# Down rows gathered into a staging place and copied for each block, row stores on ScalarE's queue, nine casts a head

### What is the reference?

```python
def reference(x, Wq, Wk, Wv, Wo, gate_w, expert_bias, shared_gate_w, shared_up_w,
              shared_down_w, experts_gate_up, experts_down):      # names shortened
    xn = _layernorm(x)
    # attention: 16 heads of 128, ALiBi bias, causal
    q = (xn @ Wq.T).reshape(b, s, H, DH)          # k and v alike
    scores = jnp.einsum('bqhd,bkhd->bhqk', q, k) / math.sqrt(DH)
    attn = softmax(jnp.clip(scores, -1024.0, 1024.0) + alibi_mask)
    z = jnp.einsum('bhqk,bkhd->bqhd', attn, v)
    out = jnp.einsum('bqhd,ohd->bqo', z, Wo.reshape(d, H, DH))
    # mixture: 16 experts of 1024, 2 a token, and a shared one
    scores = jax.nn.sigmoid(xn @ gate_w)
    _, selected = jax.lax.top_k(scores + expert_bias[None, :], 2)
    top_scores = top_scores / (top_scores.sum(-1, keepdims=True) + 1e-20)
    shared = _silu(xn @ shared_gate_w) * (xn @ shared_up_w) @ shared_down_w
    for e in range(16):
        g, u = jnp.split(xn @ experts_gate_up[e], 2, axis=-1)
        routed = routed + comb[:, e:e + 1] * (_silu(g) * u @ experts_down[e])
    return x + out * _silu(shared + routed)
```

### What does the change do?

Down rows are gathered into two new places, `stg0` and `stg1`, once per change of expert, and copied to `wdn` for every block: half 0 by ScalarE, half 1 by VectorE. A half's gather waits for the copy of the block before instead of for TensorE's matmuls, and the matmuls wait for the copy. Half 0 is gathered ahead of the gate-up quarters, half 1 behind them. The first block's down rows are gathered after the attention stage. Because the staging places lie over `wo0` to `wo3` and `wo8` to `wo11`, twelve instead of four tiles of the output weights are cast in DRAM and loaded after the last copies, ahead of the shared down weights. The casts are 9 instead of 10 a head, every third instead of every fourth unit in the shared part, and two a block until block 13 instead of 10. The stores of the normalized rows are issued by ScalarE instead of SyncE.

```diff
@@ -226,9 +226,9 @@
 for _i in range(NU):
     _k, _h, _g = UN[_i]
     if _k in "KVQ":
-        N_CAST[_i] = (_i in (17, 19)) if _h == 0 else (_i % 2 == 1)
+        N_CAST[_i] = (_i in (17, 19)) if _h == 0 else (_i % 20 in range(1, 18, 2))
     else:
-        N_CAST[_i] = (_i - S0) % 4 == 1
+        N_CAST[_i] = (_i - S0) % 3 == 1
 
 
 def _expert_by(b):
@@ -264,7 +264,7 @@
     y_s = nc.dram_tensor("y_s", [NB * 128, 2048], F32)
     egu_b = nc.dram_tensor("egu_b", [E * 512, 8192], BF16)
     edn_b = nc.dram_tensor("edn_b", [E * 256, 8192], BF16)
-    wo_b = nc.dram_tensor("wo_b", [4, 128, 2048], BF16)
+    wo_b = nc.dram_tensor("wo_b", [12, 128, 2048], BF16)
     sdw_b = nc.dram_tensor("sdw_b", [8, 128, 2048], BF16)
 
     def sem(name):
@@ -354,6 +354,9 @@
         with ExitStack() as pa:
             wdn = sb(pa, "wdn", [128, 2, 8, 1024], BF16)
             wgu = sb(pa, "wgu", [128, 4, 8, 1024], BF16)
+
+            with ExitStack() as pb:
+                stg0 = sb(pb, "stg0", [128, 8, 1024], BF16)
             wo = [sb(pa, f"wo{i}", [128, 2048], BF16) for i in range(4)]
             with ExitStack() as pb:
                 sil = sb(pb, "sil", [128, 4, 512], F32)
@@ -368,7 +371,10 @@
                 hT = sb(pb, "hT", [128, 8, 128], BF16)
                 y_sb = sb(pb, "y", [128, 2048], F32)
             x3 = sb(pa, "x3", [128, 2, 2048], F32)
-            wo += [sb(pa, f"wo{i}", [128, 2048], BF16) for i in range(7, 12)]
+            wo += [sb(pa, "wo7", [128, 2048], BF16)]
+            with ExitStack() as pb:
+                stg1 = sb(pb, "stg1", [128, 8, 1024], BF16)
+            wo += [sb(pa, f"wo{i}", [128, 2048], BF16) for i in range(8, 12)]
 
         with ExitStack() as pa:
             y1 = sb(pa, "y1", [128, 2, 2048], F32)
@@ -378,7 +384,7 @@
             zg = sb(pa, "zg", [128, 2, 2048], BF16)
             zT = sb(pa, "zT", [128, 2, 16, 128], BF16)
 
-    xf = (xfa, xfb)
+    xf, stg = (xfa, xfb), (stg0, stg1)
 
 
     s_eps, s_id, s_c0, s_c = sem("eps_in"), sem("identity_in"), sem("mask_in"), sem("route_const_in")
@@ -403,6 +409,7 @@
     s_gu, s_dn = [sem(f"gu_in{i}") for i in range(4)], [sem(f"dn_in{i}") for i in range(2)]
     pe_gu, a_th, v_t, v_h = sem("gu_mm"), sem("tanh"), sem("silu2"), sem("h")
     pe_tr, v_hT, a_hT, pe_dn = sem("h_tr"), sem("hT_v"), sem("hT_a"), sem("dn_mm")
+    a_cp, v_cp = sem("dn_copied0"), sem("dn_copied1")
     a_y, v_y, s_yst = sem("y_a"), sem("y_v"), [sem("y_st0"), sem("y_st1")]
     s_pre, s_wo, s_wob, s_sd, s_zg = sem("out_w_cast"), sem("wo_in"), sem("wo_late_in"), sem("sdw_in"), [sem("zg_in0"), sem("zg_in1")]
     pe_zt, a_zT, v_zT = sem("z_tr"), sem("zT_a"), sem("zT_v")
@@ -447,8 +454,6 @@
             e.wait_ge(a_ap, n + 1)
             if n + 4 < 32:
                 load_x(n + 4)
-            if n < 16:
-                e.dma_start(out=xn_tm.ap()[n * 128:(n + 1) * 128], in_=xnb[:, n % 2, :]).then_inc(s_xn[n % 2], 16)
         ln_left(e)
 
         def load_bias(h):
@@ -502,6 +507,12 @@
             store_y(b, 0)
             store_y(b, 1)
 
+        e.wait_ge(s_pre, 16 * 20)
+        for i, (done, cs) in enumerate(((a_cp, range(0, 4)), (v_cp, range(8, 12)))):
+            e.wait_ge(done, NB)
+            for j, c in enumerate(cs):
+                e.dma_start(out=wo[c][:, :], in_=wo_b.ap()[4 * i + j]).then_inc(s_wob, 16)
+
 
         def load_z(t):
             if t >= 2:
@@ -515,13 +526,12 @@
 
         for i in range(4):
             e.wait_ge(s_zst[i], 16 * 16)
-        e.wait_ge(s_pre, 16 * 12)
         e.wait_ge(pe_gu, 4 * (NB - 1) + 2)
         e.dma_start(out=sdw[:, :, :], in_=sdw_b.ap().rearrange("c p s -> p c s")).then_inc(s_sd, 16)
         e.wait_ge(pe_gu, 4 * NB)
         load_z(0)
         for c in range(4):
-            e.dma_start(out=wo[12 + c][:, :], in_=wo_b.ap()[c]).then_inc(s_wob, 16)
+            e.dma_start(out=wo[12 + c][:, :], in_=wo_b.ap()[8 + c]).then_inc(s_wob, 16)
         load_z(1)
         store_y(NB - 1, 0)
         store_y(NB - 1, 1)
@@ -570,13 +580,21 @@
 
         last_gu, last_dn = e.to_reg(E * 512 - 1), e.to_reg(E * 256 - 1)
 
+        known = [-1]
+
+        def cast_by(b):
+
+            ex = _expert_by(b)
+            assert done[0] >= 12 * (ex + 1)
+            for i in range(known[0] + 1, ex + 1):
+                e.wait_ge(s_pc[i % 4], 16 * 12 * (i // 4 + 1))
+            known[0] = max(known[0], ex)
+            return ex
+
         def gather_gu(b, q):
             if b > 0:
                 e.wait_ge(pe_gu, 4 * (b - 1) + q + 1)
-            ex = _expert_by(b)
-            assert done[0] >= 12 * (ex + 1)
-            if q == 0 and (b == 0 or ex > _expert_by(b - 1)):
-                e.wait_ge(s_pc[ex % 4], 16 * 12 * (ex // 4 + 1))
+            ex = cast_by(b)
             e.indirect_dma_start(
                 out=wgu[:, q, :, :].rearrange("p c n -> p (c n)"), out_offset=None,
                 in_=egu_b.ap()[0:512 * (ex + 1)],
@@ -585,10 +603,10 @@
 
         def gather_dn(b, q):
             if b > 0:
-                e.wait_ge(pe_dn, 2 * (b - 1) + q + 1)
-            ex = _expert_by(b)
+                e.wait_ge(v_cp if q else a_cp, b)
+            ex = cast_by(b)
             e.indirect_dma_start(
-                out=wdn[:, q, :, :].rearrange("p c n -> p (c n)"), out_offset=None,
+                out=stg[q][:, :, :].rearrange("p c n -> p (c n)"), out_offset=None,
                 in_=edn_b.ap()[0:256 * (ex + 1)],
                 in_offset=bass.IndirectOffsetOnAxis(ap=didx[:, b, q:q + 1], axis=0),
                 bounds_check=last_dn, oob_is_err=False).then_inc(s_dn[q], 16)
@@ -633,8 +651,6 @@
                 e.wait_ge(s_tok, 16)
                 e.wait_ge(pe_av, HEAD0[15])
                 gather_x(0)
-                for q in range(2):
-                    gather_dn(0, q)
 
         e.wait_ge(pe_u, NU)
         for q in range(4):
@@ -649,27 +665,30 @@
         e.wait_ge(v_u, FREED[NU - 1][1])
         for i in range(4):
             e.wait_ge(s_zst[i], 16 * 16)
+        for q in range(2):
+            gather_dn(0, q)
         loaded = 0
         for b in range(NB):
             if b + 1 < NB:
+                gather_dn(b + 1, 0)
                 for q in range(4):
                     gather_gu(b + 1, q)
                 if b + 2 < NB:
                     gather_x(b + 2)
-                for q in range(2):
-                    gather_dn(b + 1, q)
-            for i in range(2 if b < 11 else 1):
+                gather_dn(b + 1, 1)
+            for i in range(2 if b < 14 else 1):
                 cast()
-            if b >= 18 and b % 2 == 0 and loaded < 12:
-                load_wo(loaded)
+            if b >= 18 and b % 4 == 0 and loaded < 4:
+                load_wo(4 + loaded)
                 loaded += 1
-            if 24 <= b < 36:
-
-                c = b - 24
+            if 22 <= b < 42:
+
+                c = b - 22
                 if c < 8:
                     e.dma_start(out=sdw_b.ap()[c], in_=dr["sdw"].ap()[c]).then_inc(s_pre, 16)
                 else:
-                    e.dma_start(out=wo_b.ap()[c - 8], in_=dr["wo"].ap()[4 + c]).then_inc(s_pre, 16)
+                    w = c - 8 if c < 12 else c - 4
+                    e.dma_start(out=wo_b.ap()[c - 8], in_=dr["wo"].ap()[w]).then_inc(s_pre, 16)
         e.wait_ge(pe_dn, 2 * NB)
         for i in range(2):
             e.wait_ge(s_yst[i], 16 * NB)
@@ -839,7 +858,7 @@
         def down(b, hf, fcs):
             for fc in fcs:
                 if fc == 0:
-                    e.wait_ge(s_dn[hf], 16 * (b + 1))
+                    e.wait_ge(v_cp if hf else a_cp, b + 1)
                     if b > 0:
                         e.wait_ge(a_y, 2 * (b - 1) + hf + 1)
                         e.wait_ge(v_y, 2 * (b - 1) + hf + 1)
@@ -895,8 +914,8 @@
         z_tr(0)
         e.wait_ge(s_sd, 16)
         shared_down(0)
-        e.wait_ge(s_wo, 16 * 12)
-        e.wait_ge(s_wob, 16 * 4)
+        e.wait_ge(s_wo, 16 * 4)
+        e.wait_ge(s_wob, 16 * 12)
         for t in range(16):
             if t > 0:
                 e.wait_ge(v_o1, 4 * t)
@@ -1199,11 +1218,20 @@
                 e.wait_ge(pe_dn, 2 * b)
             e.tensor_copy(out=hT[:, 0:4, :], in_=trb[0][:, 0:4, :]).then_inc(v_hT, 1)
 
+        def dn_in(b):
+
+            e.wait_ge(s_dn[1], 16 * (b + 1))
+            if b > 0:
+                e.wait_ge(pe_dn, 2 * b)
+            e.tensor_copy(out=wdn[:, 1, :, :], in_=stg[1][:, :, :]).then_inc(v_cp, 1)
+
         x_out(0)
+        e.wait_ge(s_sca, 16 * 32)
         for b in range(NB):
             hidden(b, 0)
             h_out(b)
             hidden(b, 1)
+            dn_in(b)
             if b + 1 < NB:
                 x_out(b + 1)
             y_out(b, 0)
@@ -1289,6 +1317,9 @@
             ln_out(n)
             if n >= 1:
                 ln_evac(n - 1)
+            if n < 16:
+                e.wait_ge(a_ap, n + 1)
+                e.dma_start(out=xn_tm.ap()[n * 128:(n + 1) * 128], in_=xnb[:, n % 2, :]).then_inc(s_xn[n % 2], 16)
```

(12 more changed lines are left out.)

### Where does the old version spend its time?

One profiled execution on the slowest core, in us unless ns is written; L12 is line 12 of the kernel. 1 busy time (PEld: TensorE's weight loads), 2 busy tenths in 40 slices (PEclk: granted clock), 3 DMA queues, 4 the chain that ended last, 5 costly groups with the idle time before them and its releaser, 6 DMA issues.

```text
span 3887.9 us, 72137 instructions; the slowest of 8 cores (3845.4 to 3887.9 us)
## 1 busy us (share of the span) xinstructions
PE 3455.1 (89%) x26682; PEld 2016.1 (52%) x26682; DVE 1495.7 (38%) x2598; ACT 1306.2 (34%) x1936; POOL 559.5 (14%) x680
## 2 busy tenths in 40 slices
PE   4799999999999999999897889588987878899999
PEld 2566666666666666676343444234443333444444
DVE  4655555554555555554133322112221111123444
ACT  4755555554555555554121211011111111111111
POOL 0000000000000000000003133122322222221111
PEclk9899999999999999999998999899999999999999
DMA  8699999999999999999975989978679797957664
GB/s 243 224 124 123 121 117 119 122 123 120 114 118 122 120 118 123 119 125 124 197 123 69 195 138 137 234 229 296 207 248 291 206 308 239 314 201 259 210 229 168
DMA packets 174529, 682.18 MB, mean 175 GB/s; under 512 B 87344, under 2 KB 88368, under 8 KB 123824
## 3 DMA queue, kind: packets, MB, share of 16 engines
q0 software_dynamic: 91984, 507.39, 72.2%
q1 hardware_dynamic: 82208, 170.19, 14.5%
HBM read 1231.47 MB, written 291.10 MB: 392 GB/s over the span
## 4 chain that ended last, share of the span: by engine, by line
PE 72%; DMA 20%; issue 4%; DVE 1%; ACT 1%; SPq 1%; another core or an unknown queue 0%; POOL 0%; DVEq 0%; ACTq 0%; POOLq 0%
PE bank L722 21%; PE bank L718 12%; PE bank L828 10%; DMA wgu<-egu_b,gidx 8%; DMA wdn<-edn_b,didx 7%; PE bank L781 6%; PE bank L758 6%; PE bank L849 6%; PE bank L905 5%; PE bank L889 3%; DMA xfa<-x_fm 2%; PE bank L730 1%; DMA xn_tm<-xnb 1%; DMA xt<-x_tm 1%; PE bank L761 1%
## 5 line engine op out<-in xcount | busy, mean ns | idle before, releaser
L1309 ACT ACTIVATE pbf<-sc,alibi_t 128x512 bf16<-128x512 f32 (+3 forms) x1280 | 837.0, 659 | 1028.4 <-DVE sc L972 1022.6
L972 DVE SCALAR_TENSOR_TENSOR sc<-bank,negq_t 128x512 f32<-128x512 f32 (+3 forms) x1280 | 775.8, 611 | 856.8 <-PE bank L758 479.7
L722 PE MATMUL bank<-r,wslab 128*128 128x512 bf16 x4096 | 1020.5, 383 | 16.2 <-issue 15.2
L828 PE MATMUL bank<-wgu,xT 128*128 128x512 bf16 x3008 | 698.9, 394 | 122.6 <-DMA wgu<-egu_b,gidx 122.5
L718 PE MATMUL bank<-wslab,r 128*128 128x128 bf16 x8192 | 548.3, 221 | 51.2 <-issue 51.2
L828 PEld LDWEIGHTS bank<-wgu,xT 128*128 128x128 bf16 x3008 | 300.8, 101 | 515.4 <-issue 192.9
L722 PEld LDWEIGHTS bank<-r,wslab 128*128 128x128 bf16 x4096 | 372.9, 99 | 343.2 <-issue 38.1
L718 PEld LDWEIGHTS bank<-wslab,r 128*128 128x128 bf16 x8192 | 486.6, 99 | 63.8 <-issue 58.6
L781 PE MATMUL bank<-v,pbf 128*128 128x129 bf16 x4352 | 459.8, 221 | 28.7 <-issue 17.6
L758 PE MATMUL bank<-q,k 128*128 128x512 bf16 (+3 forms) x1280 | 446.8, 349 | 16.2 <-issue 14.3
L781 PEld LDWEIGHTS bank<-v,pbf 128*128 128x128 bf16 x4352 | 328.2, 98 | 187.1 <-issue 41.4
(11 more groups left out here) (137 smaller groups left out, 2015.5 us busy)
## 6 DMA issues: line engine op xcount, KB each, us to landing
egu_b<-egu POOLq DMA_DIRECT2D x128, 1024.0 KB, 21.7
edn_b<-edn POOLq DMA_DIRECT2D x64, 1024.0 KB, 20.1
y_s<-y SPq DMA_DIRECT2D x94, 512.0 KB
xt<-x_tm SPq DMA_DIRECT2D x32, 1024.0 KB, 7.6
x<-x_tm SPq DMA_DIRECT2D x16, 1024.0 KB, 9.3
out_tm<-x SPq DMA_DIRECT2D x16, 1024.0 KB, 5.7
wslab<-wk POOLq DMA_DIRECT2D x16, 512.0 KB, 11.6
wslab<-wv POOLq DMA_DIRECT2D x16, 512.0 KB, 15.1
```

The costliest lines, as they stand in the source:

```text
L722: mm = e.matmul(bk[:, :], wslab[:, us % 4, kc, :], src[:, kc, (g % 4) * 512:(g % 4 + 1) * 512], start=(kc == 0), stop=(kc == 15))
L828: mm = e.matmul(bank[2 * j + hf][:, :], xT[:, kc, :], wgu[:, q, kc % 8, j * 512:(j + 1) * 512], start=(kc == 0), stop=(kc == 15))
L972: e.scalar_tensor_tensor(out=sc[:, n % 3, c0:512], in0=bank[3 + n % 3][:, c0:512], scalar=1024.0, in1=negq[:, h % 2, 0:512 - c0], op0=ALU. ...
L1309: e.activation(pbf[:, n % 4, c0:512], sc[:, n % 3, c0:512], AF.Exp, bias=alib[:, h % 2, col:col + 1], scale=1.0).then_inc(a_p, 1)
```

### What were the times without the change?

| | before |
|---|---|
| median of 3 runs | 3922.44 us (3907.93 to 4152.09) |
| profiled execution, its own time | 3889.45 us |
| profiled execution, span of the slowest core | 3887.9 us (cores 3845.4 to 3887.9) |
| TensorE matmul busy | 3455.1 us (89%) |
| VectorE, ScalarE, GpSimd busy | 1495.7, 1306.2, 559.5 us |
| chain that ended last | PE 72%, DMA 20%, issue 4% |
| of it gathers of gate-up, of down | 8%, 7% |
| layer norm and first projections | 0 to about 200 us |
| expert stage | about 2240 to 3526 us |

### Faster or slower?

The edit cost 1.6% of the run time.

The changed kernel took 3979.6 us (median of 4 runs, 3975.4 to 3984.5). The ratio to the kernel before is 1.0165, 95% interval 1.0124 to 1.0206: slower by some 65 us.

What follows compares the result with a forecast made beforehand. TensorE was taken to set the expert stage's pace, held up by gathers at each change of expert. Terms -46 + 22 + 20 + 10 + 5 - 30 = -19 us, with a further -20 us, gave about 3880 us, range 3815 to 3955.

Steps and rivals of the forecast that it cites:

- step 1: Expert stage, changes of expert: most of 45.9 us down waits go (-46 us); 2 MB ahead of gate-up costs 22 us.
- step 2: Expert blocks: ScalarE's 128x8192 copy takes about 7 us and fits behind the down half still running.
- Step 4: First 14 expert blocks: nine more casts, where DMA engines are already 0.96 busy, cost +20 us.
- Step 5: Attention: one cast fewer a head changes little; no term in the sum.
- Step 3: Expert blocks, ahead of down half 1: VectorE's copy costs at most 1 us a block.
- the way to the slower side: VectorE's copy at one element per ns ends about 5 us late; 47 blocks make 4110 us; chance of slower 0.10.
- Step 6: Layer norm, first 150 us: row stores on their own queue save 2 us on each of 16 tiles, -30 us.
- Step 7: First block waits for its down rows, +5 us; tail's loads wait for last copies and 4 MB more, +10 us.
- Step 8: Stores and casts beside the down rows: no longer crowded by them, a further -20 us.

Runs made afterwards that it cites:

- short copy: Changed kernel with ScalarE's copy of down half 0 cut to one piece of eight after the first block; about 3917 us, ratio 1.0058.

### Why was the prediction wrong?

Forecast were 3880 us, a small gain, with 3815 to 3955 us as its range; the kernel took 3979.6 us, 1.65% more than before. Two steps failed above all: the exchange of down waits for gate-up waits was held to win 24 us and won nothing (step 1), and ScalarE's copy was held to be free and cost about 30 us (step 2). The other terms that were mis-sized, casts, attention, row stores, first block and tail, nearly cancel or are smaller.

**The main cause.** The staging of the down rows, with the loads that it pushed back, costs 1.5% by itself: the changed kernel with the old cast schedule had a ratio of 1.0149 (1.0120 to 1.0179). The moved casts come out about even (steps 4 and 5). The staging's largest part, about half (29 us of 58 us, mean of the cores), is that ScalarE's 7.0 us copy stands ahead of GpSimd's gathers. GpSimd issues in order, and the next block's half 0 may be gathered only once the copy of this block has emptied the staging place; the gate-up gathers stand behind that one. They start 6.4 to 9 us into the block instead of 4.4 us. With the copy on VectorE, 2.3 us, and nothing else altered, they start at 4.4 us again, and the kernel took 3958 us against 3995 us for the changed kernel on the same chip, a ratio of 1.0082 against 1.0157. The rest of the staging's cost is the last stage (16 to 19 us) and the first block (16 to 18 us). And the gain that was to pay for it did not come, which is step 1.

**Step 1: most of the 45.9 us of down waits go, and gate-up gets back 22 us for the 2 MB ahead of it, a net of -24 us.** This step failed, by some 30 us. The down waits went: no wait for a down gather is left on TensorE, 14.3 us for VectorE's copy are. But the waits for gate-up rows took their place in full. In blocks 17 to 45 (mean of the eight cores) TensorE waited 89.2 us for weights before, 44.7 us for gate-up and 44.5 us for down rows. With the copy on VectorE, so without the late issue, it waited 92.7 us, 81.2 us of it for gate-up rows. With ScalarE's copy cut to about 1 us, and old casts, it waited 85.4 us, and blocks 1 to 45 took 1240 us against 1234 us before, where 24 us less was forecast. So moving down rows ahead of gate-up rows moved the wait instead of removing it. Why the sum stays was not tried. The rise of core 3's gate-up wait from 122.5 us to 233.1 us is thus mostly this exchange and the moved casts (169.4 us with the old casts), and the late issue is the smaller part of it: 98.1 us against 81.2 us in blocks 17 to 45, 226.9 us against 209.0 us over the whole run, changed kernel against the copy on VectorE. The late issue, which was not among the terms, costs 20 us in blocks 17 to 45, about 30 us in all.

**Step 2: ScalarE's copy takes about 7 us and fits behind the running down half.** The size was right (7025 ns), and for TensorE it does fit: its down matmuls never waited for ScalarE's copy. What failed is the price of nothing. A copy off TensorE's path was held to be free, and who else waits for it was not asked. GpSimd did, 309.2 us in all. The length of that wait is not its price: before the change GpSimd had stood 528.0 and 182.0 us for TensorE before its gate-up and down gathers, and now stands 407.2 us for TensorE and 309.2 us for the copy. The price is that the first gate-up gather of each block goes out 2 us later, or more where casts run. The copy has a second cost that moving the gather showed: the copy stands ahead of the tanh, so half 0 must land before the first tanh of its block. With half 0 gathered behind gate-up TensorE waited 223.8 us for the hidden rows, and the ratio was 1.0265.

**Step 3: VectorE's copy costs at most 1 us a block, or, as the way to the slower side, ends 5 us late.** The first held: it takes 2.3 us, ends before TensorE needs it but for 8 times, 14.3 us in all, and the feared 4110 us did not come. The 0.5 ns an element that the forecast took for the pace of the PSUM copies is not what its row gives (692 ns for 1024 elements, 0.68 ns); the copy within SBUF was faster than either, 0.28 ns. The kernel was slower for a reason that was not named.

**Step 4: nine more casts among the blocks cost 20 us.** They cost 62 to 66 us. The first eight blocks have one expert, no rows are moved for them, and two casts beside each cost little (25.4 us a block before, where the shortest blocks anywhere take 23.1 us); from block 9 on experts change nearly every block or two, and 12 casts instead of 3 now fall on blocks 9 to 16. 66 us for 9 casts is 7 us a cast, on DMA engines that were 0.97 busy there instead of 0.87; most of it is gate-up waits (75.7 us instead of 35.5 us with the casts alone moved, mean of the eight cores), and most of the rest is slower matmuls (209 us busy instead of 192 us). With the casts moved back that stretch fell from 304 us to 244 us; with only the casts moved in the kernel before it rose from 242 us to 307 us.

**Step 5: one cast fewer a head changes little.** It gave 69 us on the one chip where kernels with both schedules were traced: block 1 began at 2248 us with ten casts a head (changed kernel, old casts) and at 2179 and 2180 us with nine (half 0 gathered later; short copy). Between different chips the difference is anything from 19 to 69 us (2179 to 2217 us against 2236 to 2248 us). The step took the full DMA engines (0.99 busy) for harmless, since TensorE waited for no weights. It did stand for "issue" there, 47.2 us between 200 and 1780 us ahead of the value projections, and that fell to 23.7 us. Steps 4 and 5 cancel, by luck: +66 us in blocks 9 to 16, +3 and +7 us in the blocks around them and -69 us ahead of them leave +7 us, and the kernel before with only the casts moved took 5 us more on that chip (mean of the cores). The ratios were 1.0008 and 1.0038, neither clear of 1.

**Step 6: the row stores on a queue of their own give 30 us.** They gave about 9 us: the first score matmul starts at 190.4 us instead of 199.5 us, mean of eight cores, and at 200.5 us with only the casts moved. A store still takes 7.5 us from issue to landing as a median, where it took 8.9 us (core 3): queueing behind a load on SyncE was the smaller part of its time. The Trainium skill, "DMA: Bandwidth & Descriptors", section "Issuing engines are not separate DMA queues", says that transfers of all issuing engines run on the same 16 DMA engines and interleave, so a second issuer saves only issue time. The traces agree but for a little: about 1 us less a store.

**Step 7: +5 us for the first block and +10 us for the tail.** They measured +16 us (from the start of block 0 to that of block 1: 33 us before, 49 us after, mean of eight cores) and +18.5 us. In the first block the tanh waits behind ScalarE's copy of rows that are gathered only once attention is over; ScalarE waited 35.2 us for them, and TensorE 15.9 us for the hidden rows. With the copy on VectorE the first block took 45 us. The wait before the last stage:

```profile
3583.14 5.34 PE L868 MATMUL bank<-wdn,hT 128*128 128x512 bf16 x24 [0.89 <-ACT hT L1376]
3606.01 1.87 PE L899 MATMUL trb<-identb_t,zg 128*128 128x128 bf16 x16 [17.53 <-DMA zg<-z_s]
```

```profile
3570.64 15.04 SPq L514 DMA_DIRECT2D wo<-wo_b  x8
3585.99 0.37 SPq L530 DMA_DIRECT2D sdw_t<-sdw_b  x1
3586.46 1.88 SPq L520 DMA_DIRECT2D zg<-z_s  x1
```

SyncE issues the eight output weights over 15 us, then the 4 MB of shared down weights at 3586 us, when TensorE is within 3 us of needing them; before the change they were issued 16 us before the last block's end. The first rows of z go out behind them, at 3586.46 us, where they had gone out 9 us before the last block's end; they are what TensorE waits for. With the old order put back the last stage was 5 us shorter, not 16 to 19: the rest is put down to the 4 MB more that are loaded there, by what is left over.

**Step 8: a further -20 us because down rows no longer crowd stores and casts.** Nothing of it was seen; it was argued from no row.

The account of the changed kernel with the old casts against the kernel before, by the starts of the blocks (means of the eight cores): +18 us first block, -11 us ahead of it (the layer norm), +6 us in blocks 1 to 16, +28 us in blocks 17 to 45, +16 us last stage make 57 us, and the spans differ by 56.5 us. The runs on one chip say the same: 58 us, mean of the cores.

### What carries over to other kernels?

When a buffer is freed by a copy instead of by the matmuls that read it, look at the queue of whoever waits for it: an engine that issues gathers in order passes the copy's length on to every gather behind it, and the engine that copies passes the gather's landing on to its own next work. Before a wait is booked as a gain, ask whether the rows that now go first only push the others back: here the sum of both waits in blocks 17 to 45 was 85 to 93 us without the late issue and 89 us before. Put background transfers where nothing is gathered, here the eight blocks with one expert, and price one cast by the stretch it lands in (69 us given back for 15 casts fewer in attention and 6 more behind it, 7 us for each at changes of expert) and not by its bytes. A small gain of many terms is not a forecast: two terms of 60 us that were written as "little" and 20 us happened to cancel.

### What did the runs show of the hardware that was not expected?

Taking one cast in ten out of attention lowered the DMA engines' busy share from 0.99 to 0.80, about twice the drop that the number of casts would give; with the old casts it was 0.98 again, with only the casts changed in the kernel before 0.83, and 0.75 with the short copy. TensorE's waits labelled "issue" ahead of the value projections (core 3, 200 to 1780 us) went with it: 54.7 us at 0.98, 47.2 us at 0.99, 34.7 us at 0.83, 23.7 us at 0.80 and 17.4 us at 0.75. What TensorE waits for there, no run shows.

The same code up to block 1 took 2179 to 2217 us on different chips, mean of eight cores, where with ten casts a head it took 2236 to 2248 us. The kernels with ten casts were not traced on the slowest of these chips. The kernel before, with ten, differs as much from chip to chip in its whole time (3864 us on one, 3898 us on the other, mean of the cores), so the new schedule need not be its cause. What sets it stays open.
